# Routed layers of an eight-thousand-token decoder: slot rows counted by a matrix product instead of gathered, residual spilled within the shared pass

## The edit

find_slots no longer finds a tile for each slot and fetches its row. The counts go to HBM as before and come back with one partition for each of the 64 tiles, once as they are and once shifted by one tile; a 65th partition holds zeros and the first tile's counts. Their difference is what each position's count grows by from one tile to the next (the last column is set to 128). A second matrix holds, for each tile and slot, whether the slot lies at or beyond the tile's last count. The product of the two, with the 65 rows as contraction, gives for each slot the 127 counts of the slot's own tile, and in the last column 128 times the number of tiles before it. VectorE compares the counts with the slot's number, ScalarE copies the last column beside the results, and one sum gives the token. Products are made in groups of four 128 x 128 blocks, 16 groups in the first routed layer and 32 in the second. The first layer works in two halves of 32 experts. The spill of x leaves find_slots: each quad of x is written to x_dram by the shared pass as soon as the quad's residual is done, and the shared pass ends with a wait for these writes.

```diff
@@ -1490,7 +1495,13 @@
                         sp.wait_ge(k.score_ready, t + 1)
                     sp.dma_start(rows[:, :, D:D + E], w_quad[:, b, 0:4 * E].rearrange("p (q e) -> p q e", q=4)
                                  ).then_inc(k.w_out_ready[b], 16)
-            tile_pipeline(sp, step, 3, count=QUADS)
+                if active(it, 3, ends):
+                    sp.wait_ge(k.res_ready, it - 2)
+                    sp.dma_start(k.x_dram[bass.ds((it - 3) * QW, QW), :].rearrange("(q p) c -> p q c", p=P),
+                                 k.x[:, bass.ds((it - 3) * QW, QW)].rearrange("p (q c) -> p q c", q=4)
+                                 ).then_inc(k.spill_ready, 16)
+            tile_pipeline(sp, step, 4, count=QUADS)
+            sp.wait_ge(k.spill_ready, 16 * QUADS)
             for b in range(2):
                 sp.wait_ge(k.x_out_ready[b], 8 * QUADS)
                 sp.wait_ge(k.w_out_ready[b], 8 * QUADS)
@@ -1801,104 +1812,150 @@
 def find_slots(k, ps, r):
-
-
     nc = k.nc
     E, NB = r.E, r.NB
-    cend = k.x[:, 0:E * TILES]
-    le = k.x[:, TILES * D // 2:TILES * D // 2 + E * TILES]
-    parts = E if r.name == "L0_ffn" else P
-    per = E * TILES // parts
-    counts = (k.held[0:E, :] if r.name == "L0_ffn" else k.probT[:, 1, :])
-    LOADS = 8
+    ROWS = TILES + 1
+    CW = E * P
+    half = min(E, 32)
+    halves = [(e, e + half) for e in range(0, E, half)]
+    if NB == 1:
+        counts = k.held[0:E, :]
+        here, ahead = k.x[:, 0:CW], k.held[:, 0:CW]
+        wide = k.held[:, 0:2 * half * P].bitcast(BF16)
+        steps = [k.probT[:, 0:2, :].rearrange("p b n -> p (b n)").bitcast(BF16), wide[:, 0:half * P]]
+        after = [k.prob[:, :, :].rearrange("p b n -> p (b n)").bitcast(BF16), wide[:, half * P:2 * half * P]]
+        after = [a[:, 0:half * P] for a in after]
+        steps = [a[:, 0:half * P] for a in steps]
+    else:
+        counts = k.probT[:, 1, :]
+        here, ahead = k.x[:, 0:CW], k.x[:, CW:2 * CW]
+        steps = [k.prob[:, 0, :].bitcast(BF16)[:, 0:CW]]
+        after = [k.held[:, :].bitcast(BF16)[:, 0:CW * NB]]
+    parts = E if NB == 1 else P
+    by_head = [a.rearrange("p (e t) -> p e t", t=P) for a in (here, ahead)]
+    steps = [a.rearrange("p (e t) -> p e t", t=P) for a in steps]
+    after = [a.rearrange("p (e b t) -> p e b t", b=NB, t=P) for a in after]
+    groups = [(i, e, b) for i, (first, last) in enumerate(halves) for e in range(0, last - first, 4) for b in range(NB)]
+    LE = 8 if NB == 1 else 1
+    BANKS = 4
     with nc.Block() as block:
         @block.sync
         def _(sp):
-            xs = k.x_dram[0:T, :].rearrange("(n p) c -> p n c", p=P)
-            for c in range(LOADS):
-                w = TILES // LOADS
-                sp.dma_start(xs[:, c * w:(c + 1) * w, :],
-                             k.x[:, c * w * D:(c + 1) * w * D].rearrange("p (n c) -> p n c", c=D)
-                             ).then_inc(k.spill_ready, 16)
-            sp.dma_start(k.cum_dram[0:E * TILES, :].rearrange("(p n) t -> p (n t)", p=parts), counts).then_inc(k.spill_ready, 16)
-
+            rows = k.cum_dram[0:E * TILES, :].rearrange("(p n) t -> p (n t)", p=parts)
+            for c in range(4):
+                w = parts // 4
+                sp.dma_start(rows[c * w:(c + 1) * w, :], counts[c * w:(c + 1) * w, :]).then_inc(k.counts_out, 16)
             sp.wait_ge(k.zero_ready, 1)
             sp.dma_start(k.x_dram[T:T + P, :], k.zeros[:, 0:D]).then_inc(k.spill_ready, 16)
             sp.dma_start(r.table[T:T + P, :], k.zeros[:, 0:r.TW]).then_inc(k.spill_ready, 16)
-            sp.wait_ge(k.ends_ready, 1)
-            sp.dma_start(k.cend_dram[0:E * TILES].rearrange("(p n) -> p n", p=parts), k.tile_ends[0:parts, 0:per]).then_inc(k.spill_ready, 16)
-            sp.wait_ge(k.spill_ready, 16 * (LOADS + 4))
-            sp.dma_start(cend, k.cend_dram[0:E * TILES].partition_broadcast(P)).then_inc(k.spill_ready, 16)
-            sp.wait_ge(k.spill_ready, 16 * (LOADS + 5))
+            sp.wait_ge(k.counts_out, 64)
+            tiles = k.cum_dram[0:E * TILES, :].rearrange("(e n) t -> n e t", n=TILES)
+            for i, (first, last) in enumerate(halves):
+                w = (last - first) // 2
+                for e in (first, first + w):
+                    sp.dma_start(by_head[0][0:TILES, e:e + w, :], tiles[:, e:e + w, :]).then_inc(k.cum_ready[i], 16)
+                    sp.dma_start(by_head[1][0:TILES - 1, e:e + w, :], tiles[1:TILES, e:e + w, :]).then_inc(k.cum_ready[i], 16)
+                sp.dma_start(by_head[1][TILES - 1:TILES, first:last, :], tiles[TILES - 1:TILES, first:last, :]
+                             ).then_inc(k.cum_ready[i], 16)
+                sp.dma_start(by_head[1][TILES:ROWS, first:last, :], tiles[0:1, first:last, :]).then_inc(k.cum_ready[i], 16)
+            sp.wait_ge(k.spill_ready, 16 * (QUADS + 2))
         @block.gpsimd
         def _(pool):
             nc.gpsimd.memset(k.zeros[:, :], 0.0).then_inc(k.zero_ready, 1)
+            pool.wait_ge(k.zero_ready, 1)
+            nc.gpsimd.memset(here[TILES:ROWS, :], 0.0).then_inc(k.row64_ready, 1)
+            pool.wait_ge(k.row64_ready, 1)
+            for i in range(len(halves)):
+                if i:
+                    pool.wait_ge(k.step_done, i)
+                nc.gpsimd.memset(steps[i][0:TILES, :, P - 1:P], float(P)).then_inc(k.cols_done, 1)
+                pool.wait_ge(k.cols_done, 2 * i + 1)
+                nc.gpsimd.memset(steps[i][TILES:ROWS, :, P - 1:P], 0.0).then_inc(k.cols_done, 1)
+                pool.wait_ge(k.cols_done, 2 * i + 2)
+
+        @block.tensor
+        def _(pe):
+            for g, (i, e, b) in enumerate(groups):
+                if b == 0:
+                    done = sum(last - first for first, last in halves[:i]) + e + 4
+                    pe.wait_ge(k.cols_done, 2 * i + 2)
+                    pe.wait_ge(k.step_done, i + 1)
+                    pe.wait_ge(k.ends_le, -(-done // LE))
+                if g >= BANKS:
+                    pe.wait_ge(k.row_tile, g - BANKS + 1)
+                for u in range(4):
+                    mm = nc.tensor.matmul(ps[:, g % BANKS, u * P:(u + 1) * P], after[i][0:ROWS, e + u, b, :],
+                                          steps[i][0:ROWS, e + u, :], start=True, stop=True)
+                mm.then_inc(k.row_psum, 1)
+
+        @block.scalar
+        def _(act):
+            for g in range(len(groups)):
+                act.wait_ge(k.row_cmp, g + 1)
+                if g >= 2:
+                    act.wait_ge(k.row_sum, g - 1)
+                bank = ps[:, g % BANKS, :].rearrange("p (u t) -> p u t", t=P)
+                nc.scalar.activation(k.row_le[:, g % 2, :, P - 1:P], bank[:, :, P - 1:P], ACT.Copy).then_inc(k.row_tile, 1)
         @block.vector
         def _(dve):
-            nc.vector.tensor_copy(k.tile_ends[0:parts, 0:per].rearrange("p (n o) -> p n o", o=1),
-                                  counts.rearrange("p (n t) -> p n t", t=P)[:, :, P - 1:P]).then_inc(k.ends_ready, 1)
-            dve.wait_ge(k.spill_ready, 16 * (LOADS + 5))
-            count = Count(0, 99)
-            tiles = k.slot_tile[:, 0:r.units].rearrange("p (e b) -> p e b", b=NB)
-            rows = k.slot_row[:, 0:r.units].rearrange("p (e b) -> p e b", b=NB)
-            for b in range(NB):
-                nc.vector.tensor_scalar(le, cend, k.consts[:, C_SLOT + b:C_SLOT + b + 1], None, ALU.is_le).then_inc(k.slotchain_ready, 1)
-                dve.wait_ge(k.slotchain_ready, count.next())
-                nc.vector.tensor_reduce(tiles[:, :, b:b + 1].rearrange("p e o -> p (e o)"),
-                                        le.rearrange("p (e n) -> p e n", n=TILES), AX.X, ALU.add).then_inc(k.slotchain_ready, 1)
-                dve.wait_ge(k.slotchain_ready, count.next())
-
-            base = k.consts[:, C_TOKEN0:C_TOKEN0 + E].rearrange("p (e o) -> p e o", o=1).broadcast_to([P, E, NB])
-            nc.vector.scalar_tensor_tensor(rows, tiles, float(TILES - 1), base, ALU.min, ALU.add).then_inc(k.slotchain_ready, 1)
-            dve.wait_ge(k.slotchain_ready, count.next())
-
-    G = 4
-    steps = r.units // G
-    with nc.Block() as block:
-        @block.gpsimd
-        def _(pool):
-            def step(it, par, ends):
-                if active(it, 0, ends):
-
-                    pool.wait_ge(k.index_ready, it + 1)
-                    if positive(G * (it - 1)):
-                        pool.wait_ge(k.within_ready, G * (it - 1))
-                    pool_pause(k, pool, k.pause_find, 4, it)
-                    for q in range(G):
-                        nc.gpsimd.indirect_dma_start(
-                            out=k.rows[:, par, q, :], out_offset=None, in_=k.cum_dram[0:E * TILES, :],
-                            in_offset=bass.IndirectOffsetOnAxis(ap=k.slot_index[:, par, q:q + 1], axis=0),
-                            bounds_check=E * TILES - 1, oob_is_err=True).then_inc(k.rows_ready[par], 16)
-            tile_pipeline(pool, step, 2, count=steps)
-
```

(107 more changed lines are left out.)

## The computation

```python
# L0_ffn: E = 64 experts, each token picks 8, CAP = 128 slots an expert, in order of tokens
order = jnp.argsort(flat_e)
sorted_e = flat_e[order]
pos = jnp.arange(Sk) - offsets[sorted_e]
xe = jnp.zeros((E, CAP, H), x.dtype).at[sorted_e, pos].set(x[order // K], mode='drop')
h = silu(einsum('ech,efh->ecf', xe, w1)) * einsum('ech,efh->ecf', xe, w3)
ye = einsum('ecf,ehf->ech', h, w2)
out = segment_sum(vals * flat_w[:, None], flat_t, num_segments=T)
return out + silu(x @ shared_gate.T) * (x @ shared_up.T) @ shared_down.T

# L2_ffn: E = 16 experts, each picks its cap = 1024 best tokens
scores = sigmoid(h @ gate_w.T)
topk_score, topk_ids = jax.lax.top_k(scores.T, cap)
xin = h[topk_ids]
...
out = zeros_like(h).at[topk_ids.reshape(-1)].add(flat)
return out + shared
```

## The kernel as it stood

| what | value |
|---|---|
| time, median of 3 runs | 5789.74 us (5786.64 to 5791.56) |
| time of the profiled execution | 5806.9 us |
| its span | 5805.1 us |
| PE busy | 4256.0 us (73%) |
| DVE busy | 3164.7 us (55%) |
| POOL busy | 2416.9 us (42%) |
| ACT busy | 1915.3 us (33%) |
| indirect DMAs of L1871 | 192, 195.9 us busy on POOL, 1020 ns each |
| granted TensorE clock, mean of the span | 0.83 |
| DMA | 149.79 MB, mean 26 GB/s |

### Its profile

One profiled execution on the slowest core, in us unless ns is written; L12 is line 12 of the kernel. 1 busy time (PEld: TensorE's weight loads), 2 busy tenths in 40 slices (PEclk: granted clock), 3 DMA queues, 4 the chain that ended last, 5 costly groups with the idle time before them and its releaser, 6 DMA issues. The chain is left out here.

```text
span 5805.1 us, 287455 instructions
## 1 busy us (share of the span) xinstructions
PE 4256.0 (73%) x120752; PEld 3384.4 (58%) x120752; DVE 3164.7 (55%) x11531; ACT 1915.3 (33%) x5257; POOL 2416.9 (42%) x4365
## 2 busy tenths in 40 slices
PE   6989966054799887734898999204886998858987
PEld 5877743032566676612677886102554887757866
DVE  3545569232344577779454555533332656775556
ACT  3544421011344333323454452001222553325632
POOL 3434410476333466600333441066885445653310
PEclk9989977555899756656899998557997998988989
DMA  3000000433100111100000001112332000000001
GB/s 80 4 7 18 18 20 25 88 63 56 31 0 0 23 27 27 26 8 0 2 0 8 19 19 31 35 49 65 72 78 55 0 1 19 18 10 2 0 1 29
DMA packets 375650, 149.79 MB, mean 26 GB/s; under 512 B 218848, under 2 KB 365280, under 8 KB 375040
## 3 DMA queue, kind: packets, MB, share of 16 engines
q1 hardware_dynamic: 334416, 104.91, 7.5%
q0 software_dynamic: 40960, 40.93, 4.3%
HBM read 101.34 MB, written 43.87 MB: 25 GB/s over the span
## 5 line engine op out<-in xcount | busy, mean ns | idle before, releaser
L850 DVE TENSOR_REDUCE rowmax<-ps 128x16 f32<-128x1024 f32 x512 | 627.2, 1225 | 797.8 <-PE ps L536 797.8
L554 PE MATMUL ps<-qT,kblock 32*64 32x64 f32 x36864 | 987.4, 237 | 26.4 <-issue 20.2
L418 POOL TENSOR_TENSOR vareps<-meanvar,eps 128x1 f32<-128x1 f32 x576 | 110.3, 191 | 1818.8 <-DVE negmean L829 1818.8
L554 PEld LDWEIGHTS ps<-qT,kblock 32*64 32x64 f32 x36864 | 818.8, 141 | 75.3 <-issue 27.3
L536 PE MATMUL ps<-kblock,qT 32*64 32x128 f32 x16384 | 829.5, 305 | 9.7 <-issue 9.0
L578 PE MATMUL ps<-v,probT 64*64 64x64 f32 x36864 | 801.5, 235 | 10.2 <-ACT probT L754 3.5
L578 PEld LDWEIGHTS ps<-v,probT 64*64 64x64 f32 x36864 | 718.2, 148 | 110.9 <-issue 107.0
L754 ACT ACTIVATE probT<-ps 128x1024 f32<-128x1024 f32 x512 | 524.5, 1024 | 738.3 <-PE ps L565 738.0
L455 POOL TENSOR_TENSOR kblock<-kT,key_scale 128x512 f32<-128x512 f32 x576 | 601.5, 1044 | 85.1 <-ACT kT L734 56.8
L536 PEld LDWEIGHTS ps<-kblock,qT 32*64 32x64 f32 x16384 | 501.4, 143 | 148.3 <-issue 120.1
L637 PE MATMUL ps<-consts,xn 128*128 128x128 f32 x576 | 193.4, 336 | 366.7 <-ACT xn L739 156.8
(11 more groups left out here) (311 smaller groups left out, 9406.1 us busy)
## 6 DMA issues: line engine op xcount, KB each, us to landing
ctxT<-in_ctxT SPq DMA_DIRECT2D x256, 64.0 KB, 1.8
held<-in_g_w SPq DMA_DIRECT2D x16, 836.0 KB
ctxT<-in_ctxT SPq DMA_DIRECT2D x256, 32.0 KB, 1.8
table<-prob SPq DMA_DIRECT2D x32, 256.0 KB, 2.3
x_dram<-x_res SPq DMA_DIRECT2D x16, 512.0 KB, 6.3
x_res<-x_dram SPq DMA_DIRECT2D x16, 512.0 KB, 7.2
x_res<-in_x SPq DMA_DIRECT2D x8, 512.0 KB, 7.1
x_res<-in_e_w SPq DMA_DIRECT2D x64, 64.0 KB
```

The source lines that it names most:

```text
L554: mm = nc.tensor.matmul(out, k.kblock[rows, buf, h, S * b:S * b + S], k.qT[rows, buf, S * b:S * b + S], start=not softmax or (first and h ...
L850: nc.vector.tensor_reduce(spread, heads, AX.X, ALU.max).then_inc(k.max_raw, 1)
```

## Measured

Run time went down by 2.9%.

The changed kernel took 5616.77 us (median of 4 runs, 5614.28 to 5627.66) against 5789.56 (5786.64 to 5791.56): ratio 0.9709, 95% interval 0.9694 to 0.9725. That is 172.8 us less, inside the range of 5558 to 5625, and 28 us above the 5589 forecast. Its profiled execution took 5615.16 us with a span of 5613.3 us.

The account below looks back on a forecast made before the run. Serial slot-finding stages, with TensorE idle, were taken as the bound: 364 us removed, 163 added (DMA 41, VectorE 72 + 29 + 11, bubbles 10), so 201 saved: 5789.7 - 201 = 5589 us, range 5558 to 5625.

Parts of the forecast that it names:

- What bounded the stages before: Both slot-finding stages: the core does one thing after another, TensorE standing still, so every microsecond saved there shortens the end.
- A later gain or loss by TensorE's clock: Follow-up with useless sums: shorter standstill lowers TensorE's later clock, returning some 20 us; long standstill then gives about 5800.
- VectorE in the new stages: New find_slots: 48 groups 72 us, 24 tile-end comparisons 29, three subtractions 11, bubbles and small operations 10.
- The price of the DMAs: New find_slots: at about 230 GB/s, first layer's 2 MB out and 2 MB in take 23 us, second layer 10.
- The last quad of the spill: End of the shared pass: the spill's last quad now ends it, costing 4 us in each layer.
- the strongest way to end slower: Shared pass: spill DMAs on the table-writing queue delay each of 32 quads by 6.5 us or more, giving 5800; slower 0.01.
- What is removed: Old slot-finding stages: 136.5 + 227.8 = 364 us, mostly gathers and, in the first layer, the spill; all goes.
- The forecast's 1.35 us for one gather: Old slot-finding stages: GpSimd issues the gather of one row per slot at about 1.35 us each.

## Review

### Why the direction held and the gain came out smaller

**The main cause.** The kernel is 172.8 us faster (ratio 0.9709, interval 0.9694 to 0.9725) because the rows are no longer fetched by 192 indirect DMAs issued one by one by GpSimd, while TensorE and ScalarE stand still. With the matrix product alone, the spill left where it was, the kernel took 5645.5 us against 5794.9, 149.4 less (ratio 0.9741, 0.9725 to 0.9757). Moving the spill alone saved 21.5 us (5773.4 us; 0.9962, 0.9948 to 0.9976), and 23 to 29 us on top of the matrix product. The stages shrank from 136.5 to 80.8 us and from 227.8 to 83.8 us in the first two traces.

**What bounded the stages before: right.** The forecast read that nothing else runs while slots are found, so that the stages' length goes to the end one to one. A kernel with the new code and useless VectorE sums of about 205 us at the end of the stages took 5820.3 us, 203.5 more than the one without them (198 when each is set against the kernel before of its own runs). A later gain or loss by TensorE's clock was a rival for the difference between trace and timed runs; had the longer standstill given some 20 us back, that kernel would have taken 5800.

**VectorE in the new stages: right.** Forecast 122 us: 48 groups of 1.5, 24 comparisons with tile ends of 1.2, three subtractions, bubbles of 10. Measured 46.7 + 70.8 = 117.5 us: groups of 1.45 us (70), comparisons of 1.2 (28), subtractions of 4.39, 4.38 and 2.27 (11), and twelve waits of VectorE, 10.2 us, for matmuls that need a comparison just made; these overlap by 2 us with what the 1.45 already counts. The matmuls and ScalarE's copies are hidden as forecast; ScalarE's 0.18 us runs beneath VectorE's next operation.

**The price of the DMAs: too low.** The failed step is that the rate of the old spill and counts together (6.2 MB in 27.3 us, 230 GB/s) was carried over to the new transfers. The forecast had 33 us for counts out and in, both layers; they took 34.1 + 12.9 = 47 us. In the first layer 2 MB out took 16.2 us, and the first 2 MB in took 17.9 us, 117 GB/s.

The slow load has two causes: one that runs of its own show, and one that is read from the trace. The first is the destination. Loads of the same rows in the same 512-byte pieces took 12.5 us and ran at 205 GB/s into partitions 0 to 63 and at 203 into 64 to 127; into all 128 they took 9.8 us and ran at 304. So half the partitions cost a third of the rate. The Trainium skill, page "SBUF — State Buffer", section "Door 1: The DMA port swizzle", says that DMA bandwidth depends on how many of 16 ports the partitions reach, and partitions 0 to 63 reach the even ones only. The trace agrees in direction; by the count of ports alone the rate would be half, an estimate, and 0.67 of it was measured.

The second has to explain why the load in the stage took 5.4 us more than the one of 64 whole rows. Half of its bytes are the copies shifted by one tile, to 63 partitions. The loads of whole rows sent 16 semaphore updates each, 192 for twelve. The six loads that VectorE waits for sent 84 for a count of 96, which comes out if each shifted copy ran on 9 of the 16 engines and one update stood for the other 7; meanwhile the busy share of the DMA engines fell to 6 tenths, near 9/16. The Trainium skill, page "DMA: Bandwidth & Descriptors", section "Why a DMA increments its semaphore by 16 and not by 1", has a DMA spread over the largest number of engines up to 16 that divides the slowest dimension of both its sides; by that, a copy to 63 partitions uses 9, and the trace agrees with its 84 updates. The nine engines then carry 176 KB each where an even spread has 128. At the 12.8 GB/s an engine of the 64-row load that is an estimated 4 us more, most of the 5.4. A shifted load cut in 48 and 15 partitions wasn't tried, so the worth of mending it isn't measured.

For the writes the cause is open. The same 2 MB left in at most 12.9 us when they went as one DMA from 64 partitions (in the kernel with only the spill moved), against 16.2 as four DMAs of 16 partitions, but no run changed this alone.

**The last quad of the spill: overpriced, the shared pass nearly untouched.** Four us each were forecast for the wait at the end of the shared pass. In the first layer the next stage began 2.7 us after the last residual where it had begun 0.3 us after it, so the wait is 2.4 us. The rest of that shared pass kept its length (247.2 us before, 247.5 after), and the strongest way to end slower, 32 quads held up by their spill, didn't happen: with only the spill moved, the kernel was 21.5 us faster.

**What is removed: too much was counted.** The forecast took 227.8 us for the old second stage, from one trace whose execution took 5806.9 us where the timed ones took 5789.6. Profiled again, the same kernel had 215.8 us there, the 128 gathers taking 176.0 us instead of 187.5. Two more kernels that gather have 176 and 177 us for them. The 12 us belong to one execution and could not have been gained: three of its 32 steps of four gathers took 8.7 to 9.1 us instead of 5.36, the first of them because VectorE gave the next indices late. Why it did is open. The forecast's 1.35 us for one gather holds within a step of four; over the stage it was 187.5 / 128 = 1.46 us in this trace and 1.38 in the next. It was no term of the sum.

**Passes behind the second routed layer: 8 us unforeseen, cause open.** The reload and two attention passes that follow take 755.3 to 759.5 us in all four traces of kernels with gathers, and 764.9 to 767.9 us in all four with the matrix product, the one with the long standstill too. The forecast had no change there. The clock does not sort the two groups (granted clock 0.94 to 0.95 in both): a matrix kernel with PE busy for 645.4 us in them took 765.1 us, a gather kernel with 645.3 us took 757.5. As many matmul instructions added to the kernel before left it at 757.6 us. Those matmuls raised the wait for issue of one later matmul group from 2.6 to 6.6 us, nearly what the matrix kernels have (7.6 to 8.1), and the passes were no longer for it. The new places of tiles in SBUF are a candidate that no run tested.

The sum of the misses: 14 us of DMA less 3 of spill waits, 12 of gathers counted too long, 8 in the later passes, less 4 on VectorE, together 27 us, where 28 lie between the 201 us forecast and the 173 measured. That it closes so well is partly chance: single executions of the kernel before lie between 5786 and 5804 us. And that the time stayed in the range, 8 us from its upper end, owes something to luck as well, since the 12 and the 8 us were in no term of the forecast.

### What to carry to other kernels

A stage in which one engine issues a small indirect DMA per unit, while the others stand idle, is worth a dense reformulation: price it by the slowest engine that has to touch each result, here 1.45 us for 512 counts of four units against 5.36 us for their four gathers. Price a transfer by a row that has the same number of partitions, as well as the same piece size, and look at how it is cut: six loads of which two went to 63 partitions took 17.9 us, where whole rows of the same size took 12.5. Before the length of a stage of gathers enters a sum, compare the profiled execution's own time with the timed runs: where it is 17 us longer, the excess sits somewhere, and may sit in the very stage that is to be removed, as 12 of them did here.

### What the hardware showed beyond what was expected

- 512-byte pieces from HBM: 205 GB/s into partitions 0 to 63, 203 into 64 to 127, 304 into all 128.
- Loads of 64 or 128 partitions show 16 semaphore updates each; six loads of which two go to 63 partitions show 84 and not 96, as if the two ran on 9 engines.
- A chain of 128 gathers took 187.5 us in one execution of a kernel and 176.0 in another, with the GpSimd instruction unchanged at 1.01 us in both. Three steps of 8.7 to 9.1 us instead of 5.36 make up the difference.
- TensorE stood still about 205 us longer, and the kernel took 203.5 us more (5820.3 - 5616.8): the rest was neither faster nor slower by more than a few us.
- 192 more matmuls between loops raised the issue wait of a later matmul group from 2.6 to 6.6 us without making its passes longer.
